# The first pair's projections and rotation inside the preparation, and another order of ScalarE and VectorE work in attention

## The edit

In the preparation, the four groups are run as a pipeline (normalise, turn, latents, natural products by group in turn), and after the third group TensorE makes QR0, KR0 and QL0 of the first pair into three banks of the preparation, VectorE rotates the first two, ScalarE makes their high parts and GpSimd and VectorE the low parts of the queries. Semaphores and buffers that both parts use (`t1`, `qhi`, `qlo`) are now made outside them. Attention begins with the other half of the prologue. In the stages, ScalarE takes the high parts of QL1 before those of the output and the high parts of the rotation a tile earlier (chunk 0 at tiles 3 and 4 in place of 4 and 5, keys of chunk 1 at tile 0 in place of 1), and VectorE does two of its side jobs behind the first maximum of a tile in place of before it.

```diff
 # prepare: VectorE
-            for g in range(NCH):
-                normalise(g)
-            for g in range(NCH):
-                low_parts(g)
-                if g == 2:
-                    split_first_weights()
+            def rotate_first():
+                dve.wait_ge(tables_loaded, 32)
+                for n, name in enumerate(("QR0", "KR0")):
+                    dve.wait_ge(misc_ready, n + 1)
+                    nc.vector.tensor_tensor(t1[:, n, :], first_banks[name][:, :], keep["cosv"][:, 0:CH], ALU.mult).then_inc(rope_in, 1)
+                    nc.vector.stream_shuffle(sh[:, n, :], first_banks[name][:, :], PAIRSWAP).then_inc(rope_in, 1)
+                for n in range(2):
+                    dve.wait_ge(rope_in, 2 * n + 2)
+                    nc.vector.tensor_tensor(sh[:, n, :], sh[:, n, :], keep["sinv"][:, 0:CH], ALU.mult).then_inc(rope_sin, 1)
+                for n in range(2):
+                    dve.wait_ge(rope_sin, n + 1)
+                    nc.vector.tensor_tensor(t1[:, n, :], t1[:, n, :], sh[:, n, :], ALU.add).then_inc(rope_sum, 1)
...
+            normalise(0)
+            normalise(1)
+            low_parts(0)
+            normalise(2)
+            low_parts(1)
+            normalise(3)
+            split_first_weights()
+            low_parts(2)
+            rotate_first()
+            first_latent_low()
+            low_parts(3)
 # prepare: GpSimd
+            pool.wait_ge(hi_done, 4)
+            for e, rows in ((0, slice(0, 64)), (1, slice(64, P))):
+                ge(pool, rope_lo, e)
+                nc.gpsimd.tensor_tensor(qlo[e][rows, 0:CH], t1[rows, 0, :], qhi[e][rows, 0:CH].bitcast(F32), ALU.subtract).then_inc(rope_lo, 1)
 # prepare: ScalarE (the end of its list)
+            take_xT(3)
+            natural(2)
+            first_latent_hi()
+            keys_hi(3)
+            q1_hi(3)
+            first_rope_hi(0)
+            q2_hi(3)
+            first_rope_hi(1)
+            natural(3)
 # prepare: TensorE (the end of its list)
+            latents(2)
+            turn(3)
+            natural(2)
+            project_first()
+            latents(3)
+            natural(3)
 # attend: TensorE
-            for name in PROLOGUE:
+            for name in PROLOGUE[3:]:
                 project(0, None, name, 0, 0)
 # attend: ScalarE
-                        if t == TPC + 2:
-                            out_hi(s, 0, misc(i, b, "Yp1") if earlier else None)
+                        if more and t == TPC + 2:
+                            latent_hi(i, b, 1, 1 - b)
                         exponent(s, t, 0)
...
-                        if more and t == TPC + 2:
-                            latent_hi(i, b, 1, 1 - b)
                         if has and (t == 0 or t > TPC):
                             take_turned(sp, tp, 1, 0)
+                        if t == TPC + 2:
+                            out_hi(s, 0, misc(i, b, "Yp1") if earlier else None)
                         exponent(s, t, 1)
...
-                        if more and t in (TPC, TPC + 1):
-                            rope_hi(s + 1, 0, 1 - b, (t - TPC,))
-                        if earlier and t == 1 and more:
+                        if more and t in (TPC - 1, TPC):
+                            rope_hi(s + 1, 0, 1 - b, (t - TPC + 1,))
+                        if earlier and t == 0 and more:
                             rope_hi(s, 1, b, (1,))
+                        if not earlier and t == 1:
+                            rope_hi(0, 1, 0)
...
-            for c in range(2):
-                latent_hi(0, None, c, 0)
-                rope_hi(0, c, 0)
+            latent_hi(0, None, 1, 0)
 # attend: VectorE
-                        if more and t == 2:
-                            rope_products(i, b, "KR0", s + 1)
-                        if more and t == 3:
-                            latent_low(i, b, 0, s + 1, 1 - b)
...
+                        if more and t == 2:
+                            rope_products(i, b, "KR0", s + 1)
                         if more and t == 3:
+                            latent_low(i, b, 0, s + 1, 1 - b)
                             rope_products(i, b, "QR1", s + 1)
...
-            rope_products(0, None, "QR0", 0)
-            rope_products(0, None, "KR0", 0)
-            rotate_first()
-            latent_low(0, None, 0, 0, 0)
+            first_keys_low()
             rope_products(0, None, "QR1", 0)
             rope_products(0, None, "KR1", 0)
-            latent_low(0, None, 1, 0, 0)
 # attend: GpSimd
-            for g in range(4):
+            for g in (2, 3):
                 rope_low(0, g, 0, (rope_sum, 4))
```

More of the change, by code:

```diff
@@ L83, in prepare @@
         x_loaded = [sem(f"x_loaded{g}") for g in range(NCH)]
-        wkg_loaded = sem("wkg_loaded")
+        wkg_loaded, a_first_loaded, tables_loaded = sem("wkg_loaded"), sem("a_first_loaded"), sem("tables_loaded")
         y_zeroed, ident_loaded, folded = sem("y_zeroed"), sem("ident_loaded"), sem("folded")
@@ L89, in prepare @@
         hi_copied, lo_done, ahead_loaded, xT_stored = sem("hi_copied"), sem("lo_done"), sem("ahead_loaded"), sem("xT_stored")
+        misc_ready, rope_in, rope_sin, rope_sum, hi_done, latent_lo, rope_lo = (
+            keep[n] for n in ("misc_ready", "rope_in", "rope_sin", "rope_sum", "hi_done", "latent_lo", "rope_lo"))
+        t1, qhi, qlo, khi = keep["t1"], keep["qhi0"], keep["qlo0"], keep["khi"][0]
+        sh = keep["xtf"][:, :, :].rearrange("p k (g c) -> p (k g) c", c=CH)
+        first_banks = {"QR0": ps_t[0][1], "KR0": ps_t[1][0], "QL0": ps_t[1][1]}
         block = ctx.enter_context(nc.Block())
@@ L100, in _ @@
                     sp.dma_start(wkg[:, :, :], d["wkg"]).then_inc(wkg_loaded, 16)
+                if g == 2:
+                    sp.dma_start(keep["raw_a"][:, :], d["a"][0]).then_inc(a_first_loaded, 16)
             for name, to in (("cos", keep["cosv"]), ("sin", keep["sinv"])):
-                sp.dma_start(to[:, :], d[name]).then_inc(ahead_loaded, 16)
-            sp.dma_start(keep["raw_a"][:, :], d["a"][0]).then_inc(ahead_loaded, 16)
+                sp.dma_start(to[:, :], d[name]).then_inc(tables_loaded, 16)
             sp.dma_start(keep["raw_b"][:, :], d["b"][0]).then_inc(ahead_loaded, 16)
@@ L110, in _ @@
             sp.wait_ge(xT_stored, 16 * NCH)
-            sp.wait_ge(ahead_loaded, 16 * 4)
+            sp.wait_ge(ahead_loaded, 16)
             sp.wait_ge(keep["causal_loaded"], 16)
@@ L160, in split_first_weights @@
             def split_first_weights():
-                dve.wait_ge(ahead_loaded, 16 * 4)
+                dve.wait_ge(a_first_loaded, 16)
                 raw = keep["raw_a"][:, 640:1024]
@@ L169, in split_first_weights, with first_latent_low @@
                 nc.vector.tensor_tensor(keep["llo"][:, :], ps_t[0][0][:, 0:256], keep["lhi"][:, :].bitcast(F32), ALU.subtract).then_inc(keep["a_split"], 1)
-            for g in range(NCH):
-                normalise(g)
-            for g in range(NCH):
-                low_parts(g)
-                if g == 2:
-                    split_first_weights()
+            def rotate_first():
[10 more added lines that the diff above has]
+                    nc.vector.tensor_tensor(t1[:, n, :], t1[:, n, :], sh[:, n, :], ALU.add).then_inc(rope_sum, 1)
+            def first_latent_low():
+                ps = first_banks["QL0"]
+                dve.wait_ge(hi_done, 2)
+                nc.vector.tensor_tensor(qlo[1][0:64, 0:CH], ps[0:64, :], qhi[1][0:64, 0:CH].bitcast(F32), ALU.subtract).then_inc(latent_lo, 1)
+                nc.vector.tensor_tensor(qlo[0][64:P, 0:CH], ps[64:P, :], qhi[0][64:P, 0:CH].bitcast(F32), ALU.subtract).then_inc(latent_lo, 1)
+            normalise(0)
[9 more added lines that the diff above has]
+            low_parts(3)
         @block.gpsimd
@@ L182, in _ @@
             pool.wait_ge(y_zeroed, 1)
+            pool.wait_ge(hi_done, 4)
+            for e, rows in ((0, slice(0, 64)), (1, slice(64, P))):
+                ge(pool, rope_lo, e)
+                nc.gpsimd.tensor_tensor(qlo[e][rows, 0:CH], t1[rows, 0, :], qhi[e][rows, 0:CH].bitcast(F32), ALU.subtract).then_inc(rope_lo, 1)
+            pool.wait_ge(rope_lo, 2)
         @block.scalar
@@ L194, in take_xT, with keys_hi @@
                     nc.scalar.activation(xT[:, k, g * CH:(g + 1) * CH], ps_t[g % 2][k][:, :], ACT.Copy).then_inc(xT_ready, 1)
[L196 to L200, removed]
+            def keys_hi(g):
                 s = slice(g * CH, (g + 1) * CH)
[L202 to L205, removed]
                 b, c = g // 2, g % 2
@@ L211, in _, with q1_hi, q2_hi, natural @@
                 nc.scalar.activation(keep["khi"][b][1][0:64, cs], ps_l[2][0:64, :], ACT.Copy, scale=SCALE).then_inc(hi_copied, 1)
+            def q1_hi(g):
                 act.wait_ge(latent_ready, 3 * g + 2)
-                nc.scalar.activation(keep["q1hi"][:, s], ps_l[0][:, :], ACT.Copy).then_inc(hi_copied, 1)
```

(107 more changed lines are left out.)

## The computation

```python
xn = layernorm(x)
# attention
q_latent, kv_latent = xn @ wq_down, xn @ wkv_down          # 192 and 64 wide
q_c = (q_latent @ wq_nope).reshape(b, t, 16, 128)
q_r = apply_rope((q_latent @ wq_rope).reshape(b, t, 16, 64), cos, sin)
k_c = (kv_latent @ wk_nope).reshape(b, t, 16, 128)
k_r = apply_rope((kv_latent @ wk_rope).reshape(b, t, 16, 64), cos, sin)
v = (kv_latent @ wv_up).reshape(b, t, 16, 192)
scores = einsum('bthd,bshd->bhts', [q_c, q_r], [k_c, k_r]) / sqrt(192)
probs = softmax(where(causal, scores, min))
attn = einsum('bhts,bshd->bthd', probs, v).reshape(b, t, 16 * 192) @ wo
# experts
w = softmax of the 8 largest of (xn @ gate_w.T), scattered to 32 experts
h = silu(xn @ w_gate) * (xn @ w_up) * w
out = x + attn + h @ w_down
```

## The kernel as it stood

| | |
|---|---|
| time, median of 3 | 1176.25 us (1175.97 to 1178.59) |
| the profiled execution's own time, and its span | 1180.77 us, 1179.0 us |
| TensorE busy over the span | 1115.1 us (95%) |
| VectorE, ScalarE, GpSimd busy | 723.4, 636.7, 493.7 us |
| first projection, last projection of the prologue (TensorE) | 50.95 us, 56.24 us |
| first score matmul | 70.84 us |
| VectorE, one product with the cosine, one pair swap (128x512) | 0.69, 0.73 us |
| VectorE, two products with the sine, two sums (128x512) | 1.28, 1.29 us |
| GpSimd, a low part of 64x512 (mean) | 1.288 us |

### Profiler output for the unedited kernel

The page is one execution under the profiler, slowest core; times in us unless marked ns, Lnnn a source line. Parts: engine busy times, 40 slices in busy tenths (PEclk is TensorE's granted clock), DMA queues, the critical chain, the costliest instruction groups (busy, mean ns, idle before and its releaser), DMA issues. The chain is left out here.

```text
span 1179.0 us, 22440 instructions
## 1 busy us (share of the span) xinstructions
PE 1115.1 (95%) x7360; PEld 911.2 (77%) x7360; DVE 723.4 (61%) x1554; ACT 636.7 (54%) x1285; POOL 493.7 (42%) x386
## 2 busy tenths in 40 slices
PE   5859999999999999999999999899999999999997
PEld 3547778788788787787887887777888887888886
DVE  6657776676776776776776675545444445444444
ACT  3446666666666666666666666534343333334342
POOL 1083644643653653663653653222333332333332
PEclk9979999999999999999999999989999999999999
DMA  6101001001001001001000010065433333533332
GB/s 232 36 1 36 2 1 36 1 1 34 0 0 35 0 0 34 0 0 35 0 3 14 0 60 15 19 192 166 123 105 114 110 108 96 158 107 111 114 105 97
DMA packets 26309, 67.85 MB, mean 58 GB/s; under 512 B 3028, under 2 KB 9428, under 8 KB 26264
## 3 DMA queue, kind: packets, MB, share of 16 engines
q1 hardware_dynamic: 26120, 67.24, 18.8%
q10 hardware_dynamic: 144, 0.07, 0.0%
HBM read 62.82 MB, written 4.47 MB: 57 GB/s over the span
## 5 line engine op out<-in xcount | busy, mean ns | idle before, releaser
L736 ACT ACTIVATE prob<-ps_s,nm 128x128 f32<-128x128 f32 (+7 forms) x256 | 189.4, 740 | 209.0 <-DVE nm L896 208.1
L1339 POOL TENSOR_TENSOR hl<-hf,hh 128x512 fp32r<-128x512 f32 x96 | 123.6, 1287 | 295.4 <-ACT hh L1276 295.4
L896 DVE CUSTOM_DVE_ANT_0 ps_s<-ps_s,causal 128x128 f32<-128x128 f32 (+7 forms) x256 | 195.3, 765 | 54.4 <-PE ps_s L554 46.3
L565 PE MATMUL ps_t<-ident,prob 128*128 128x128 f32 x1152 | 177.2, 276 | 8.2 <-ACT pt L746 4.9
L565 PEld LDWEIGHTS ps_t<-ident,prob 128*128 128x128 f32 x1152 | 135.7, 141 | 36.1 <-issue 16.4
L577 PE MATMUL ps_o<-pt,kvn 128*64 128x128 f32 x2304 | 154.0, 278 | 0.5 <-DVE pt L905 0.4
L577 PEld LDWEIGHTS ps_o<-pt,kvn 128*64 128x64 f32 x2304 | 123.2, 136 | 33.3 <-issue 25.0
L905 DVE COPY pt<-ps_t 128x128 f32<-128x128 f32 (+2 forms) x192 | 102.1, 532 | 52.6 <-PE ps_t L565 52.2
L1308 DVE TENSOR_TENSOR gs<-gs,routing 128x512 f32<-128x512 f32 x64 | 44.3, 692 | 137.8 <-ACT gs L1272 137.8
L1276 ACT ACTIVATE hh<-hf 128x512 fp32r<-128x512 f32 x96 | 60.7, 633 | 121.6 <-DVE hf L1313 121.6
L1272 ACT ACTIVATE gs<-ps_g 128x512 f32<-128x512 f32 x96 | 57.4, 598 | 121.4 <-PE ps_g L1231 121.4
(11 more groups left out here) (271 smaller groups left out, 2571.4 us busy)
## 6 DMA issues: line engine op xcount, KB each, us to landing
routing<-wT_scratch SPq DMA_DIRECT2D x34, 256.0 KB, 3.7
raw_a<-in_e SPq DMA_DIRECT2D x17, 384.0 KB, 3.1
cosv<-in_e SPq DMA_DIRECT2D x17, 384.0 KB, 3.1
sinv<-wT_scratch SPq DMA_DIRECT2D x17, 384.0 KB, 3.6
raw<-in_e SPq DMA_DIRECT2D x17, 384.0 KB, 3.0
routing<-wT_scratch SPq DMA_DIRECT2D x16, 384.0 KB, 3.2
raw_a<-in_a SPq DMA_DIRECT2D x8, 512.0 KB, 3.3
raw_b<-in_b SPq DMA_DIRECT2D x8, 480.0 KB, 3.9
```

The costliest lines, as they stand in the source:

```text
L565: mm = nc.tensor.transpose(ps_t[x][:, at * P:(at + 1) * P], prob[t % 2][e][:, j * P:(j + 1) * P], ident[:, :])
L736: nc.scalar.activation(prob[t % 2][e][:, 0:len(halves) * width].rearrange("p (h k) -> p h k", k=width), ps_s[e][:, 0:len(halves), 0:width] ...
L896: nc.vector.tensor_tensor_reduce(out=s_ps, in0=s_ps, in1=bias, scale=-1.0, scalar=-MASKED, op0=ALU.add, op1=ALU.min, accum_out=nm[:, e:e + ...
L1339: nc.gpsimd.tensor_tensor(hl[:, c, :], hf[:, c, :], hh[:, c, :].bitcast(F32), ALU.subtract).then_inc(h_lo, 1)
```

## On the chip

The edit saved 3.0% of the run time.

The kernel takes 1142.1 us (median of 4 runs, 1139.57 to 1144.08) in place of 1176.2 us; the ratio is 0.9704 with a 95% interval of 0.9679 to 0.973. The profiled execution of the changed kernel took 1144.08 us (span 1142.3 us). The four executions differ with the mean granted clock of TensorE: 1139.57 and 1140.70 us at 0.999, 1143.50 and 1144.08 us at 0.994.

A forecast was written before the change was run, and what follows sets the result against it. The prediction took TensorE to bound most of attention, and its wait for GpSimd to cost time at the start. It summed 17 + 2 - 4 + 1 = 16 us saved, giving 1160 us, range 1153 to 1167.

The forecast's parts named there:

- first scores near 54 us: End of the preparation: first scores expected near 54 us in place of 70.84 us, saving 17 us.
- The charge of 4 us: First stage: GpSimd's eight pieces (10 us) for the second 512 tokens and the next pair's queued rotation cost 4 us.
- The 2 us from a clock that doesn't fall: Start of attention: some 2 us more saved because TensorE's granted clock, 0.62 there before, doesn't fall.
- 1 us for the stages' order: Later stages: the new order wins 1 us, since TensorE's named waits there are few.
- The forecast risk: Every stage: earlier rotated copies make ScalarE wait 1.3 us for GpSimd, 21 us over 16 stages, 1181 us; slower 0.04.

## Looking back

### Why the prediction fell short by half

**The main cause.** The kernel became 34 us faster, from 1176.2 to 1142.1 us, and two parts of the change did it in about equal shares. With the new preparation alone it took 1160.4 us: 17.1 us, by the ratios of the times. The new order in the stages took the other 17.8 us (20.1 us between executions of equal mean clock), of which 13.8 us come with one move alone: ScalarE copies the rotated chunks (two copies of 0.63 us) a tile earlier, where they no longer stand ahead of work that TensorE waits for. With that alone on top of the preparation the kernel took 1146.2 us.

**The preparation: about right.** The forecast was first scores near 54 us, 17 us earlier, a little won by the clock and 4 us lost in the first stage, 15 us in all. The first scores came at 54.63 us, 16.2 us earlier, and the preparation alone measured 17.1 us. The forecast rested on a wait of 14.21 us by TensorE, at a known place, with a known reason (GpSimd's rotation ahead of the low parts). The smaller terms were off, partly against each other. The charge of 4 us for a busy GpSimd in the first stage never came: TensorE waits for it nowhere between 53 and 97 us. And 1.24 us were lost that nobody had counted, since the load of the exponential's table had been hidden in TensorE's old idle time. The 2 us from a clock that doesn't fall were about the right size, but the clock did not always hold. In the profiled execution it read 0.61 in the first 3.1 us of attention, and the twelve passes ahead of the scores took 4.41 us; in the execution profiled with the new preparation alone it read 1.00 and they took 2.84 us, behind the same 1.61 us of idle time. Before the change it read 0.50 from the first scores at 70.84 us to 77 us and 0.70 in the microsecond behind; half of those 6.8 us, an estimate, is 3.4 us. What made it fall in one execution and not in the other stays open.

**The step that failed: 1 us for the stages' order.** The prediction read that TensorE was busy 461.62 us of 475, named waits of 4.4 and 3.7 us, took the rest for full and put the order at 1 us without working it out. It was worth 17.8 us. In the same 475 us the changed kernel runs 3.4% more matmuls, and a stage went from 43.2 to 41.8 us. The waits are small one by one but recur. In the kernel before, TensorE waits 0.34 us ahead of the scores of tile 3 in every stage but the first and the last. Between tiles 6 and 7 it waits 0.88 us in six of the eight stages of sequence 0, and in as many of sequence 1 0.46 and 0.25 us, for copies by ScalarE and VectorE. The list of matmul waits shows only part of the loss: the weight loads wait 9.9 and 6.2 us where the matmuls behind them wait 3.7 and 4.4. The busy time hides it too, as the records of matmuls overlap: the first projections of the kernel before are 0.39 us long each and start 0.23 us apart. The Trainium skill, page "Perfetto Trace Analysis", section "Identifying the Most-Contended Engine", says that the matmuls' busy share is a poor measure of how near TensorE is to its limit, and that the share of peak arithmetic reached and the busy share of the weight loads are to be used instead; the trace agrees as to the weight loads: in that stretch they were busy 381.34 us (80%) before and 396.67 us (84%) after.

**The forecast risk: wrong sign.** The strongest way to a slower end was that ScalarE, taking the rotated copies a tile earlier, would wait for GpSimd's sums in every stage (21 us). GpSimd's sums are ready by then: of ScalarE's waits between 55 and 725 us in the changed kernel none is for GpSimd. Instead the two copies left ScalarE's line ahead of the exponential of tile 2 and of the high part of QL1 (the second half of the next stage's query latents). ScalarE works in the order of its list: at both spots it worked back to back, 1.25 us of copies first, and TensorE stood at the end of that line. With the copies put a tile later again, all else of the change kept, the kernel took 1154.2 us.

**Is it ScalarE's line or GpSimd's freedom?** ScalarE's line. With GpSimd held to start the low part of the keys 4.1 us and that of the queries 3.8 us later in the stage, about where they were before the change, the kernel took 1142.8 us, the same. With the keys held a further 1.15 us it took 1154.0 us, by a new wait of 0.86 us at tile 4, while the gains at tiles 3 and 7 stayed. So GpSimd has some slack there, and little beyond its old time.

**The parts of the order don't add up.** Put back one at a time, QL1's order (its high part ahead of the output's) is worth 0, VectorE's order 3 and the copies' 10.5 us (1142.1, 1145.9 and 1154.2 us); all together 17.8 us. They shorten the waits at the same two spots. VectorE's earlier maximum at tile 2 counts only once ScalarE is early there; at tile 7 either the copies or QL1's order removes most of the wait. Undoing one of them alone showed too little: it was the run with one move and the two others undone that gave its size.

### What to carry to other kernels

- A wait that recurs in each stage is priced by its place: take the start of the same instruction in each stage, in two kernels, and look where the difference steps. A short list of matmul waits and a busy share of 97% hid 18 us here.
- On an engine that works through a list, ask what stands in front of the instruction for which the bottleneck waits; a copy that nobody needs yet can go into an earlier gap; here that cost nothing that the runs show. When two moves shorten one wait, test each alone as well as all but one.

### What the hardware showed that was not expected

QL1's new order brings GpSimd's low part of the keys beside VectorE's split of the next weights. The instructions of that tile on VectorE by line (count, min/median/max ns, first and last start), in the kernel with QL1's order put back:

```profile
L983 DVE CAST rhi<-raw_a x7: 349/350/350, 88.9 to 592.0; 128x384 fp32r<-128x384 f32 x7
L985 DVE TENSOR_TENSOR rlo<-raw_a,rhi x7: 557/560/560, 89.3 to 592.4; 128x384 fp32r<-128x384 f32 x7
```

and in the whole change, first by the same view, then as its timeline:

```profile
L983 DVE CAST rhi<-raw_a x7: 649/1342/1343, 89.4 to 591.5; 128x384 fp32r<-128x384 f32 x7
L985 DVE TENSOR_TENSOR rlo<-raw_a,rhi x7: 1506/1510/1514, 90.1 to 592.9; 128x384 fp32r<-128x384 f32 x7
```

```profile
340.73 2.63 POOL L1163 TENSOR_TENSOR klo<-t,khi 64x512 fp32r<-64x512 f32 x2 [0.22 <-POOL olo L1169]
...
340.89 1.34 DVE L983 CAST rhi<-raw_a 128x384 fp32r<-128x384 f32 x1
...
342.26 1.51 DVE L985 TENSOR_TENSOR rlo<-raw_a,rhi 128x384 fp32r<-128x384 f32 x1
```

A cast of 0.35 us takes 1.34 us and a subtraction of 0.56 us takes 1.51 us, while each of GpSimd's two pieces runs its 1.3 us. In all kernels with QL1's new order the cast takes 1.33 us or more in the median and the second score of tile 0 comes 0.52 us late in the next stage; in all others neither is so. That the one makes the other was not tried by itself. The Trainium skill, page "SBUF — State Buffer", section "Who interferes with whom", says that a VectorE instruction with two inputs in SBUF contends with a GpSimd instruction that reads SBUF, that a cast in a two-port mode contends with GpSimd too, and that there the one that issues first keeps the shared ports for its whole instruction while the other blocks. The trace agrees: GpSimd's first piece starts 0.16 us ahead of the cast, VectorE loses 0.99 and 0.95 us, and GpSimd's pieces lose nothing. Which mode the cast ran in no run here shows.
